# Head attention: the order of transposes, value products and projections in a slot, and the issue of its loads and stores

## What was changed

Every stage but head attention is left as it is. There a lead-in slot is added; values(s - 1) now stands at the start of slot s (ahead of the scores) instead of values(s) at the end of slot s. The projections of a slot are split into two parts of two column groups each: the first comes behind the scores, then the value transposes (k = 0) or the head transposes of the next tile (k = 1), then the output product, then the second part. ScalarE's evictions follow that order, with the exponential between the parts. VectorE adds the output product to the residual behind the transpose of the weights. Vf gets a second buffer and hb an eighth. The queue that issues loads and stores waits in each slot for the third projection product of that slot, and issues stores one slot later than before.

```diff
-    hbs = [sb("hb%d" % i, [128, D], F32, p3s) for i in range(7)]
+    hbs = [sb("hb%d" % i, [128, D], F32, p3s) for i in range(8)]
...
-    Vf = sb("Vf", [128, NCH * TT], BF16, p3s)
+    Vf = [sb("Vf%d" % i, [128, NCH * TT], BF16, p3s) for i in range(2)]
...
-    SLOTS = range(-6, NSUB + 1)
+    SLOTS = range(-7, NSUB + 1)
...
-        for s in SLOTS:
-            n = s + 6
+        for s in range(-7, NSUB + 2):
+            tau, k = tiled(s)
+            if 0 <= tau < NT:
+                e.wait_ge(S["pj3"], 33 * tau + 17 * k + 3)
+            n = s + 7
             if n < NSUB:
                 if n >= 3:
                     e.wait_ge(S["h3"], n - 2)
                 e.dma_start(out=x1b[n % 3][:], in_=x1_s[128 * n:128 * (n + 1), :],
                             ).then_inc(S["x13_%d" % (n % 3)], 16)
-            if s >= 1:
-                n = s - 1
+            if s >= 2:
+                n = s - 2
                 e.wait_ge(S["xf3"], 2 * n + 2)
-                e.dma_start(out=xf_s[128 * n:128 * (n + 1), :], in_=hbs[n % 7][:],
-                            ).then_inc(S["xf3st%d" % (n % 7)], 16)
-        for i in range(7):
-            e.wait_ge(S["xf3st%d" % i], 16 * len(range(i, NSUB, 7)))
+                e.dma_start(out=xf_s[128 * n:128 * (n + 1), :], in_=hbs[n % 8][:],
+                            ).then_inc(S["xf3st%d" % (n % 8)], 16)
+        for i in range(8):
+            e.wait_ge(S["xf3st%d" % i], 16 * (NSUB // 8))
...
         def head_transposes(tau):
+            s = 2 * tau - 3
             for b in range(2):
-                if tau:
-                    e.wait_ge(S["vTE3"], 2 * tau)
+                if s >= 1:
+                    e.wait_ge(S["OE3"], 4 * s)
+                    e.wait_ge(S["vTE3"], 2 * (s // 2 + 1))
                 for c in range(4):
                     for k in range(2):
-                        s = 2 * tau + k
+                        n = 2 * tau + k
...
-        def project(tau, k):
+        def project(tau, k, part):
             hv = hnT[tau % 2][:].rearrange("p (c t) -> p c t", t=TT)
             n = 33 * tau + 17 * k
-            if k == 0:
+            if part == 0 and k == 0:
                 e.wait_ge(S["hTE3"], 8 * (tau + 1))
                 if n:
                     e.wait_ge(S["pE3"], n - 1)
@@ -1031,8 +1036,8 @@
                     mm = e.matmul(pb[2 + n % 2][0:HD, 0:TT], wdv[:, kc, :], hv[:, kc, :],
                                   start=(kc == 0), stop=(kc == NCH - 1))
                 mm.then_inc(S["pj3"], 1)
-                n += 1
-            for j in range(4 * k, 4 * k + 4):
+            n += 1 - k + 8 * part
+            for j in range(4 * k + 2 * part, 4 * k + 2 * part + 2):
...
-            e.wait_ge(S["hTE3"], 8 * min(s // 2 + 2, NT))
+            e.wait_ge(S["hTE3"], 8 * min((s + 3) // 2 + 1, NT))
...
         for s in SLOTS:
             tau, k = tiled(s)
+            if s >= 1:
+                values(s - 1)
             if 0 <= s < NSUB:
                 scores(s)
+            if 0 <= tau < NT:
+                project(tau, k, 0)
             if 0 <= s < NSUB and k == 0:
                 value_transposes(s // 2)
+            if k == 1 and 0 <= tau + 1 < NT:
+                head_transposes(tau + 1)
             if s >= 1:
                 output(s - 1)
             if 0 <= tau < NT:
-                if k == 0:
-                    head_transposes(tau)
-                project(tau, k)
-            if 0 <= s < NSUB:
-                values(s)
+                project(tau, k, 1)
...
-        def head_out(tau, b):
+        def head_out(tau):
             hv = hnT[tau % 2][:].rearrange("p (c t) -> p c t", t=TT)
-            e.wait_ge(S["hT3"], 2 * tau + b + 1)
-            if tau >= 2 and b == 0:
+            if tau >= 2:
                 e.wait_ge(S["pj3"], 33 * (tau - 1))
-            for c in range(4):
-                do.go(e.activation(out=hv[:, 4 * b + c, :],
-                                   in_=pb[4 + 3 * b][:].bitcast(BF16)[:, 256 * c:256 * (c + 1)],
-                                   func=AF.Copy, scale=fm("gamma1")[:, 4 * b + c:4 * b + c + 1]), "hTE3")
-
-        def project_out(tau, k):
+            for b in range(2):
+                e.wait_ge(S["hT3"], 2 * tau + b + 1)
...
         for s in SLOTS:
             tau, k = tiled(s)
             proj = 0 <= tau < NT
+            if proj:
+                project_out(tau, k, 0)
             if 0 <= s < NSUB and k == 0:
                 values_out(s // 2)
-            if proj and k == 0:
-                head_out(tau, 0)
+            if k == 1 and 0 <= tau + 1 < NT:
+                head_out(tau + 1)
             if 0 <= s < NSUB:
                 e.wait_ge(S["sub3"], s + 1)
                 do.go(e.activation(out=Sm[:], in_=Sm[:], func=AF.Exp), "exp3")
             if proj:
-                if k == 0:
-                    head_out(tau, 1)
-                project_out(tau, k)
-            if 0 <= s + 4 < NSUB:
-                n = s + 4
+                project_out(tau, k, 1)
+            if 0 <= s + 5 < NSUB:
+                n = s + 5
...
-            if s >= 1:
-                n = s - 1
-                e.wait_ge(S["hb3"], n + 1)
-                for hf in range(2):
-                    e.wait_ge(S["wo3"], 2 * n + hf + 1)
-                    do.go(e.tensor_tensor(out=hbs[n % 7][:, 512 * hf:512 * (hf + 1)],
-                                          in0=pb[5 + hf][:, 0:512],
-                                          in1=hbs[n % 7][:, 512 * hf:512 * (hf + 1)], op=ALU.add), "xf3")
-            if 0 <= s + 4 < NSUB:
-                n = s + 4
+            if 0 <= s + 5 < NSUB:
+                n = s + 5
...
+            if s >= 1:
+                n = s - 1
+                e.wait_ge(S["hb3"], n + 1)
+                for hf in range(2):
+                    e.wait_ge(S["wo3"], 2 * n + hf + 1)
+                    do.go(e.tensor_tensor(out=hbs[n % 8][:, 512 * hf:512 * (hf + 1)],
+                                          in0=pb[5 + hf][:, 0:512],
+                                          in1=hbs[n % 8][:, 512 * hf:512 * (hf + 1)], op=ALU.add), "xf3")
+            if 0 <= s + 6 < NSUB:
+                n = s + 6
```

More of the change, by code:

```diff
@@ L999, in p3_sync @@
                             ).then_inc(S["x13_%d" % (n % 3)], 16)
-            if s >= 1:
-                n = s - 1
+            if s >= 2:
+                n = s - 2
                 e.wait_ge(S["xf3"], 2 * n + 2)
-                e.dma_start(out=xf_s[128 * n:128 * (n + 1), :], in_=hbs[n % 7][:],
-                            ).then_inc(S["xf3st%d" % (n % 7)], 16)
-        for i in range(7):
-            e.wait_ge(S["xf3st%d" % i], 16 * len(range(i, NSUB, 7)))
+                e.dma_start(out=xf_s[128 * n:128 * (n + 1), :], in_=hbs[n % 8][:],
+                            ).then_inc(S["xf3st%d" % (n % 8)], 16)
+        for i in range(8):
+            e.wait_ge(S["xf3st%d" % i], 16 * (NSUB // 8))
     def p3_pe(e):
         def head_transposes(tau):
+            s = 2 * tau - 3
             for b in range(2):
-                if tau:
-                    e.wait_ge(S["vTE3"], 2 * tau)
+                if s >= 1:
+                    e.wait_ge(S["OE3"], 4 * s)
+                    e.wait_ge(S["vTE3"], 2 * (s // 2 + 1))
                 for c in range(4):
                     for k in range(2):
-                        s = 2 * tau + k
+                        n = 2 * tau + k
                         if b + c == 0:
-                            e.wait_ge(S["hr3"], s + 1)
+                            e.wait_ge(S["hr3"], n + 1)
                         tr = e.transpose(
                             pb[4 + 3 * b][:].bitcast(BF16)[:, 256 * c + 128 * k:256 * c + 128 * (k + 1)],
-                            hrs[s % 4][:, 128 * (4 * b + c):128 * (4 * b + c + 1)], identb[:])
+                            hrs[n % 4][:, 128 * (4 * b + c):128 * (4 * b + c + 1)], identb[:])
                 tr.then_inc(S["hT3"], 1)
-        def project(tau, k):
+        def project(tau, k, part):
             hv = hnT[tau % 2][:].rearrange("p (c t) -> p c t", t=TT)
             n = 33 * tau + 17 * k
-            if k == 0:
+            if part == 0 and k == 0:
                 e.wait_ge(S["hTE3"], 8 * (tau + 1))
@@ L1053, in value_transposes @@
             if tau:
-                e.wait_ge(S["OE3"], 8 * tau)
+                e.wait_ge(S["OE3"], 4 * 2 * tau)
             for b in range(2):
@@ L1057, in value_transposes @@
                     tr = e.transpose(pb[4 + 3 * b][:].bitcast(BF16)[:, 128 * g:128 * (g + 1)],
-                                     Vf[:, 128 * (8 * b + g):128 * (8 * b + g + 1)], identb[:])
+                                     Vf[tau % 2][:, 128 * (8 * b + g):128 * (8 * b + g + 1)], identb[:])
                 tr.then_inc(S["vT3"], 1)
@@ L1117, in p3_pe, with project_out @@
             if 0 <= tau < NT:
-                if k == 0:
-                    head_transposes(tau)
-                project(tau, k)
-            if 0 <= s < NSUB:
-                values(s)
```

(68 more changed lines are left out.)

## The program it belongs to

```python
h = _rmsnorm(x, gamma1)                                   # x: 4096 x 1024 per core
q = (h @ Wq + bq).reshape(b, t, 16, 64)
kv = ((h @ Wdown + bdown) @ Wup + bup).reshape(b, t, 16, 128)   # Wdown: 1024 x 64
k, v = jnp.split(kv, 2, axis=-1)
att = jnp.einsum('bthd,btgd->bthg', q, k) / np.sqrt(64)   # heads x heads, per token
att = jax.nn.softmax(att, axis=-1)
out = jnp.einsum('bthg,btgd->bthd', att, v).reshape(b, t, D)
x = x + (out @ Wo + bo)
h2 = _rmsnorm(x, gamma2)
gate = jax.nn.softmax(h2 @ Wg + bg, axis=-1)
return x + jnp.einsum('btd,edf,bte->btf', h2, We, gate)
```

## Baseline

| | before |
|---|---|
| time, median of 3 runs | 4096.64 us (4092.13 to 4228.68) |
| profiled execution, its own time | 4074.33 us |
| its span, slowest core (core 5) | 4072.7 us, granted clock 0.881 |
| spans of the 8 cores | 4048.0 to 4072.7 us |
| TensorE busy, whole span | 3398.9 us (83%) |
| VectorE / ScalarE busy | 1804.4 us (44%) / 1286.4 us (32%) |
| head attention: first and last projection matmul with Wq | 2221.4 us, 3027.5 us |
| head attention, 2550 to 2650 us: TensorE / VectorE / ScalarE busy | 70.44 / 54.02 / 50.28 us, clock 0.69 |

### Its profile

One profiled execution on the slowest core, in us unless ns is written; L12 is line 12 of the kernel. 1 busy time (PEld: TensorE's weight loads), 2 busy tenths in 40 slices (PEclk: granted clock), 3 DMA queues, 4 the chain that ended last, 5 costly groups with the idle time before them and its releaser, 6 DMA issues. The chain is left out here.

```text
span 4072.7 us, 66069 instructions; the slowest of 8 cores (4048.0 to 4072.7 us)
## 1 busy us (share of the span) xinstructions
PE 3398.9 (83%) x24832; PEld 1751.0 (43%) x24832; DVE 1804.4 (44%) x2622; ACT 1286.4 (32%) x2633; POOL 254.8 (6%) x134
## 2 busy tenths in 40 slices
PE   5588888888768999999993777677776999999998
PEld 2265555555423444444441344343432444444443
DVE  1246666666532333333322555555542444444443
ACT  0065556555521221111212555555532001101100
POOL 0000000000010000000001000000000110111111
PEclk8799999999978999999996576776667999999999
DMA  9601010100077122222118011111008300111110
GB/s 226 180 24 42 32 43 32 42 32 32 22 149 143 58 60 83 83 83 83 43 36 170 32 48 38 43 43 43 33 22 164 90 26 37 63 63 63 62 42 32
DMA packets 113698, 269.23 MB, mean 66 GB/s; under 512 B 12710, under 2 KB 23974, under 8 KB 113388
## 3 DMA queue, kind: packets, MB, share of 16 engines
q1 hardware_dynamic: 74444, 202.03, 14.7%
q0 software_dynamic: 32608, 50.38, 8.0%
q10 hardware_dynamic: 6336, 12.58, 1.0%
HBM read 246.14 MB, written 69.21 MB: 77 GB/s over the span
## 5 line engine op out<-in xcount | busy, mean ns | idle before, releaser
L1396 PE MATMUL pb<-we_sb,h2T 128*128 128x512 bf16 x4096 | 905.9, 385 | 0.0
L1396 PEld LDWEIGHTS pb<-we_sb,h2T 128*128 128x128 bf16 x4096 | 405.4, 99 | 496.8 <-issue 26.9
L836 PE MATMUL pb<-xt,winp_sb 128*128 128x512 bf16 x2816 | 613.2, 381 | 3.8 <-DMA winp_sb<-winp 2.0
L1461 DVE SCALAR_TENSOR_TENSOR acc<-pb,gate,acc 128x512 f32<-128x512 f32 x512 | 384.4, 751 | 511.2 <-PE pb L1396 511.2
L836 PEld LDWEIGHTS pb<-xt,winp_sb 128*128 128x128 bf16 x2816 | 275.7, 98 | 339.2 <-issue 11.3
L820 PE MATMUL pb<-wout_sb,s_bf 128*128 128x512 bf16 x1408 | 317.1, 381 | 22.1 <-DMA wout_sb<-woutp 19.2
L879 ACT ACTIVATE su<-pb,v_cuv 128x512 bf16<-128x512 f32 x176 | 120.9, 687 | 653.3 <-PE pb L836 653.2
L918 DVE SCALAR_TENSOR_TENSOR s_bf<-pb,v_cuv,su 128x512 bf16<-128x512 f32 x176 | 132.2, 751 | 411.4 <-PE pb L836 390.2
L1039 PE MATMUL pb<-hnT,fWq_sb 128*128 128x256 bf16 x1024 | 194.5, 355 | 33.2 <-ACT Kc L1160 33.2
L820 PEld LDWEIGHTS pb<-wout_sb,s_bf 128*128 128x128 bf16 x1408 | 133.4, 98 | 187.4 <-issue 37.7
L411 PE MATMUL pb<-r_xnT,w_wk 128*128 128x256 bf16 x1024 | 148.0, 312 | 57.0 <-DVE r_hs L707 50.0
(11 more groups left out here) (189 smaller groups left out, 3982.4 us busy)
## 6 DMA issues: line engine op xcount, KB each, us to landing
r_xs<-x SPq DMA_DIRECT2D x32, 512.0 KB, 4.0
xb_s<-r_hs SPq DMA_DIRECT2D x32, 512.0 KB, 2.6
xb<-xb_s SPq DMA_DIRECT2D x32, 512.0 KB, 7.2
xr<-x SPq DMA_DIRECT2D x64, 256.0 KB, 3.8
xo<-xb_s SPq DMA_DIRECT2D x64, 256.0 KB, 4.3
x_s<-xo SPq DMA_DIRECT2D x64, 256.0 KB, 2.5
x1b<-x_s SPq DMA_DIRECT2D x32, 512.0 KB, 3.2
we_sb<-fWe POOLq DMA_DIRECT2D x8, 2048.0 KB, 63.4
```

Of the source, the lines that this page charges most:

```text
L836: mm = e.matmul(pb[2 * (j % 2) + ug][:, 0:TT2], winv[:, kc, 256 * j + 128 * ug:256 * j + 128 * (ug + 1)], xt2v[:, kc, :], start=(kc == 0), ...
L1396: mm = e.matmul(pb[n % 6][:, 0:512], hv[:, kc, 128 * i:128 * (i + 1)], wev[x][:, kc, 512 * hf:512 * (hf + 1)], start=(kc == 0), stop=(kc = ...
L1461: do.go(e.scalar_tensor_tensor(out=a, in0=pb[n % 6][:, 0:512], scalar=gates[m % 2][:, 8 * i + x:8 * i + x + 1], in1=a, op0=ALU.mult, op1=A ...
```

## Timing with the edit

The kernel now needs 2.9% less time.

The changed kernel is faster: the ratio of its time to that of the kernel before is 0.9712, with a 95% interval of 0.967 to 0.9754.

A forecast was written before the change was run, and what follows sets the result against it. The prediction took TensorE's fixed order, with its stops for evictions, to set head attention's length. Removed waits of 77.7 us plus clock gains of 27 and 10 us, about 115 us off 4,095, gave 3,980 us, range 3,915 to 4,060.

The forecast's parts named there:

- 77.7 us: Head attention: TensorE's waits for head-transpose evictions and for casts of Of go, 61.2 + 8.4 + 8.1 us.
- the waits for the eviction of Kc: Head attention, inside the projections: TensorE's waits for Qs and Kc were expected to stay.
- the way: Head attention: head transposes run a slot ahead, with an output product and two more projection groups behind them.
- The clock term: Head attention, TensorE: fewer stops bring more high-level clock, 27 us on projections and 10 us on other work.
- one projection group in four moves to the high level: Head-attention projections: 32 of the stage's 128 groups move to the high clock level, 32 x 0.84 = 27 us.
- fewer stops: Head attention, TensorE: the reason given for projection groups moving to the high clock level, 27 us.
- The slack of the softmax: Head attention, transposed weights to values: 10.8 us of slack; the exponential moves 5 to 8 us later, which should fit.
- the strongest way to a slower kernel: Head attention: values wait 5 us in each of 32 slots, 160 us added, about 4,175 us; chance of slower 0.07.

## Looking back

### Why the prediction was right, and where it was not

The stage of head attention went from 854.0 to 743.3 us, 110.7 us less, and that is nearly the whole gain of the kernel. The main cause is that TensorE no longer stops for ScalarE's evictions of the head transposes: its wait for their result, hnT, fell from 61.2 to 2.4 us, and the waits for the casts of the attention's output, Of, from 18.2 us in all to 1.7 us. That is 75.3 us of stops; the prediction had put 77.7 us on them. In all TensorE was idle for 84.1 us less. The other 8.8 us are small shifts either way, the largest of them in the waits for the eviction of Kc, which the prediction expected to stay and which fell from 33.2 to 23.5 us. The prediction also named the way: transposes a slot ahead, with an output product and projections behind them. Both halves are needed. With the transposes moved ahead and nothing else, the stage shortened by 31 us, as 34.9 us came back as waits for Qs, the next thing that ScalarE evicts. With all of the change but the transposes, which were left in their old place, it shortened by 35 us; with the whole change, by 110.7 us.

**The clock term.** The prediction gave 37 us to a higher clock, on the ground that TensorE stops less: 27 for the projections, of which one group in four would move to the high level, and 10 for the rest. In the changed kernel TensorE needed 33.4 us less for the same work, so the sum was near, in part by luck. The step that failed is "one projection group in four moves to the high level". The projections with Wq gave 12.6 us and not 27, which at 0.84 us a group (1.87 us at the low level, 1.03 at the high one) is 15 of 128 groups and not 32; the output product gave 22.0 us, and the head transposes cost 11.7 us more, since they now stand where the clock is low. The low groups around the scores stayed low, the down projection among them (402 ns a product before, 414 now).

Its ground, fewer stops, is not enough either. With VectorE's residual additions put back to their old place in the changed kernel, TensorE was idle for 242.1 us, as much as in the kernel before (244.3), and still needed 38.1 us less for the same work (581.4 against 619.5 us). With the transposes put back instead, on the same chip, it was idle for less, 213.9 us, and needed 610.1 us. With the transposes moved ahead alone it was idle for 29.2 us less than before and won only 7.3 us of busy time. So the clock term does not follow how long TensorE stops in all; it comes with the new order of the work and the places of the stops in it. The stop for hnT is one that did cost clock in its place: filling it with useless products, which left the wait to end when it did, made the kernel before 20 us faster. The time at the high level did not grow in the changed kernel (289 us of the stage before, 283 now); TensorE worked in more of it, 213 in place of 176 us, and the low level lasted 463 in place of 574 us.

**The slack of the softmax.** The prediction named as the strongest way to a slower kernel that the value products would wait for the softmax, 5 us in each of 32 slots. It counted on 10.8 us between the transposed weights and these products, less 5 to 8 us for a later exponential. It fits, with 2.7 us left in such a slot (the transpose ended at 2508.6 us, the value products began at 2511.3). But the exponential hardly moved: it began 10.2 us after the scores before and 11.7 us now. What ate the slack is the slot itself: from scores to the next value products it went from 26.9 to 19.8 us. And it fits only because VectorE's residual additions were moved behind the transpose of the weights. With these put back the value products waited 3.0 us in each of 32 slots, 96.2 us, and the stage was 70.0 us longer. So this danger was real, though smaller than 5 us a slot: even then the kernel took 4038.16 and 4064.46 us, less than the 4081.67 to 4086.68 us of the kernel before on the same chip. The prediction did not see which line of the change closes it.

**What it left out.** The prediction said nothing of where loads and stores are issued. With their old place put back into the changed kernel, the stage grew by 20 us, as TensorE's stops among the short products of scores went from 35.6 to 58.6 us; the same rule given to the kernel before alone brought 1 to 8 us. So the forecast of 3,980 us and the measured 3973.49 and 3982.59 us agree, with one term missing that would have been a loss, had the change not held the queue back, and with a clock term that was right in its sum only.

**What stays open.** That the stops among the short products are TensorE waiting for its next instructions is inferred: one packet of the instruction queue begins 2.2 to 3.3 us before TensorE goes on, in each of the 404 stops of over 1 us that were counted in three of the kernels, but nothing in the profile says what it brings. Which feature of the order sets the clock was not isolated. And why the low level returns after the short products, though TensorE does not stop for long there, was not tried.

### What to carry to other kernels

When an engine in fixed order waits for another's evictions, count how long those evictions take (here 3.0 us, and 1.1 us for what else that engine must do), and put work of at least that length that needs none of them right behind the producer; moving the producer earlier alone only hands the wait to the next reader of the same engine. Shortening a slot eats the slack of every other chain in it, so list the chains and where each will stand before believing a sum of removed waits. A stop of TensorE can also cost clock on what follows, by its place: filling one of 3.9 us per tile ahead of long products with useless ones gained 20 us, while 3.0 us more in each slot ahead of the short products cost none that shows.

### What the runs showed of the hardware

- In about 20 of the 32 working slots TensorE stopped once, for about 2 us, mostly inside a run of 192 short products (144 of 155 such stops on the eight cores of the changed kernel), with nothing in the profile to release it. In all 404 such stops of three kernels one packet of the instruction queue (16,384 bytes) had begun 2.2 to 3.3 us before TensorE went on. In one slot the stop was 1.90 us with idle DMA engines, and in the same slot 2.86 us where 112 data packets were in the way. Among the products of scores the stops come to 35.6 and 58.6 us a stage.
- Useless products in a stop made a kernel faster by 0.5% (0.9933 to 0.9969), though the output product behind them slowed from 506 to 525 ns.
- The same product took 379 or 634 ns (128x512) by the level of the clock, and its mean moved from 506 to 455 ns with the new order of the stage.
- Added stops need not cost clock: with 81.9 us more idle time in the stage, most of it just ahead of the short products of values, TensorE's busy time went from 586.1 to 581.4 us.
